# Norm scale and offset folded into the feed-forward weights, and semaphore counts set by four engines instead of five

### What does this kernel compute?

```python
x = x + attention(shift_token(x)) @ wo          # 8 heads of 64, local window of 128
h = shift_token(x)
h = (h - h.mean(-1)) / sqrt(h.var(-1) + 1e-05) * lg + lb
h = h @ w1 + b1                                  # 256 -> 2 * 682
a, g = split(h, 2)
x = x + (a * gelu(g)) @ w2 + b2
...
x = x + 0.5 * stack(layernorm(x))
x = x + state_space(layernorm(x))
x = x + 0.5 * stack(layernorm(x))
```

### What was edited?

The scale multiplies the rows of w1 while its halves are made, once for each layer and stack. The offset goes through w1 into the bias: TensorE makes 11 columns of 128 rows, each from two one-column matmuls, and VectorE adds them to b1; this is done once for each layer, for the first ahead of the first stack and for the second between the trip ahead of the loop and the loop. ScalarE then copies the transposed tile once, rounded, and VectorE subtracts that from the PSUM tile itself. VectorE no longer raises semaphores; the four others raise a quarter each.

```diff
         def start_counts(engine, part):
-            for nme in names[part::5]:
+            for nme in names[part::4]:
                 engine.sem_inc(S[nme], START)
             engine.sem_inc(started, 1)
-            engine.wait_ge(started, 5)
+            engine.wait_ge(started, 4)
...
# tensor
+            def bias_rows(l):
+                pe.wait_ge(S["raw_1"], START + 64 * (l + 1))
+                pe.wait_ge(S["const_loaded"], START + CONSTANTS)
+                starts = [c * P for c in range(HC - 1)] + [HFULL + c * P for c in range(HC - 1)] + [MIX]
+                for n, o in enumerate(starts):
+                    for k in range(KT):
+                        ins = nc.tensor.matmul(ACC[:, n:n + 1], w1_raw[:, k, o:o + P], small_raw[:, l, LB + k:LB + k + 1],
+                                               start=(k == 0), stop=(k == KT - 1))
+                ins.then_inc(S["b1_psum"], 1)
...
             def stack(b):
+                if b == 0:
+                    bias_rows(0)
...
                 for j in range(QW):
                     step(b, 0, j, False)
+                if b == 0:
+                    pe.wait_ge(S["rinvT_sb"], START + QW)
+                    bias_rows(1)
+                    pe.wait_ge(S["b1_done"], START + LAYERS)
...
# scalar
             def hi_1(n):
-                split_hi(w1_raw[:].rearrange("p k n -> p (k n)"), w1[0][:].rearrange("p k n -> p (k n)"), "raw_1", 64 * n, "rest_hi")
+                act.wait_ge(S["raw_1"], START + 64 * n)
+                act.wait_ge(S["const_loaded"], START + CONSTANTS)
+                for k in range(KT):
+                    ins = nc.scalar.activation(w1[0][:, k, :], w1_raw[:, k, :], ACT.Copy,
+                                               scale=small_raw[:, (n - 1) % LAYERS, LG + k:LG + k + 1])
+                ins.then_inc(S["rest_hi"], 1)
...
             def hidden_in(f):
                 act.wait_ge(S["hT_psum"], START + f + 1)
-                for dst in (hT[0], hTf):
-                    for k in range(KT):
-                        ins = nc.scalar.activation(dst[:, k, :], S_BANK[0][:, k * 2 * P:(k + 1) * 2 * P], ACT.Identity,
-                                                   bias=small[:, LB + k:LB + k + 1], scale=small[:, LG + k:LG + k + 1])
-                ins.then_inc(S["hT_f"], 1)
+                nc.scalar.activation(hT[0][:].rearrange("p k t -> p (k t)"), S_BANK[0][:], ACT.Copy).then_inc(S["hT_hi"], 1)
...
# vector
-            start_counts(dve, 3)
+            dve.wait_ge(started, 4)
...
             def lo_1(n):
-                split_lo(w1_raw[:].rearrange("p k n -> p (k n)"), [a[:].rearrange("p k n -> p (k n)") for a in w1], "rest_hi", 3 * n - 1, "rest_ready")
+                dve.wait_ge(S["rest_hi"], START + 3 * n - 1)
+                for k in range(KT):
+                    ins = V_.scalar_tensor_tensor(w1[1][:, k, :], w1_raw[:, k, :], small_raw[:, (n - 1) % LAYERS, LG + k:LG + k + 1],
+                                                  w1[0][:, k, :].bitcast(F32), ALU.mult, ALU.subtract)
+                ins.then_inc(S["rest_ready"], 1)
+
+            def bias_out(l):
+                dve.wait_ge(S["b1_psum"], START + l + 1)
+                b1 = small_raw[:, l, :]
+                parts = ((slice(0, P), B1A, 0, HC - 1), (slice(0, P), B1G, HC - 1, HC - 1),
+                         (slice(0, HD), B1A + HC - 1, 2 * HC - 2, 1), (slice(HD, P), B1G + HC - 1, 2 * HC - 2, 1))
+                for rows_, o, c, n in parts:
+                    ins = V_.tensor_tensor(b1[rows_, o:o + n], ACC[rows_, c:c + n], b1[rows_, o:o + n], ALU.add)
+                ins.then_inc(S["b1_done"], 1)
+                dve.wait_ge(S["b1_done"], START + l + 1)
...
             def hidden_low(f):
-                dve.wait_ge(S["hT_f"], START + f + 1)
-                V_.tensor_tensor(hT[1][:], hTf, hT[0][:].bitcast(F32), ALU.subtract).then_inc(S["hT_ready"], 1)
+                dve.wait_ge(S["hT_hi"], START + f + 1)
+                V_.tensor_tensor(hT[1][:].rearrange("p k t -> p (k t)"), S_BANK[0][:], hT[0][:].rearrange("p k t -> p (k t)").bitcast(F32),
+                                 ALU.subtract).then_inc(S["hT_ready"], 1)
```

More of the change, by code:

```diff
@@ L66 @@
 SMALL = B1G + HC
+CONSTANTS = 16 * (3 + LAYERS * (6 + 1 + 2 + 2 + 2))
 def pair_heads(hp):
@@ L225, in macaron_program @@
             x1s_loaded0 x1s_loaded1
-            stats_done mv_done var_done rstd_done hn_done hT_psum hT_f hT_hi hT_ready ga_psum gelu_done gf_done gg_hi gg_ready
+            stats_done mv_done var_done rstd_done hn_done hT_psum hT_hi b1_psum b1_done hT_ready ga_psum gelu_done gf_done gg_hi gg_ready
             w2_out x2_half bias_added x2_done xres_loaded0 xres_loaded1 out_done0 out_done1 u_stored0 u_stored1 out_stored0 out_stored1
@@ L314, in stack @@
                     sp.wait_ge(S["const_done"], START + 1)
+                if b:
+                    sp.wait_ge(S["b1_done"], START + LAYERS)
                 load_weights(0)
@@ L335, in stack @@
                     sp.wait_ge(S[name], START + (2 * b + 1) * per)
+                if b == 0:
+                    sp.wait_ge(S["b1_done"], START + 1)
                 load_weights(1)
@@ L1283, in stack @@
             def stack(b):
+                if b == 0:
+                    bias_out(0)
                 V_.tensor_copy(small[:], small_raw[:, 0, :]).then_inc(S["small_done"], 1)
@@ L1298, in stack @@
                     step(b, 0, j, False)
+                if b == 0:
+                    bias_out(1)
                 with dve.Fori(1, TRIPS) as i:
@@ L1563, in _ @@
                 input_norm()
-            dve.wait_ge(S["const_loaded"], START + 16 * (3 + LAYERS * (6 + 1 + 2 + 2 + 2)))
+            dve.wait_ge(S["const_loaded"], START + CONSTANTS)
             for l in range(LAYERS):
@@ L1584, in _ @@
             H2 = HD // 2
-            start_counts(pool, 4)
+            start_counts(pool, 3)
             def fold(x, xs, slot, loads, factors):
```

### What does the profiler show before the change?

One profiled execution on the slowest core, in us unless ns is written; L12 is line 12 of the kernel. 1 busy time (PEld: TensorE's weight loads), 2 busy tenths in 40 slices (PEclk: granted clock), 3 DMA queues, 4 the chain that ended last, 5 costly groups with the idle time before them and its releaser, 6 DMA issues.

```text
span 3533.2 us, 75290 instructions
## 1 busy us (share of the span) xinstructions
PE 3049.7 (86%) x22822; PEld 2603.8 (74%) x22822; DVE 2590.7 (73%) x7725; ACT 2247.2 (64%) x5315; POOL 1932.9 (55%) x1954
## 2 busy tenths in 40 slices
PE   0899999988999999577877775999999999999997
PEld 0788888877888888545555553788888888888887
DVE  4777777776777777388888886777777777777774
ACT  1677777777777777322222223788787777878784
POOL 1556655655566555344454443556566555666664
PEclk9999999999999999778888887999999999999998
DMA  6111111111111111100000003011111111111111
GB/s 199 44 34 39 33 33 33 34 33 33 33 34 36 40 33 33 60 8 19 25 31 19 19 19 122 25 33 36 39 36 33 33 33 33 42 37 36 35 33 42
DMA packets 177055, 138.94 MB, mean 39 GB/s; under 512 B 27411, under 2 KB 173606, under 8 KB 176934
## 3 DMA queue, kind: packets, MB, share of 16 engines
q1 hardware_dynamic: 170544, 136.95, 12.3%
q10 hardware_dynamic: 6390, 0.81, 0.2%
HBM read 83.17 MB, written 46.14 MB: 37 GB/s over the span
## 4 chain that ended last, share of the span: by engine, by line
PE 63%; DVE 14%; ACT 9%; issue 8%; POOL 3%; DMA 1%; SPq 1%; DVEq 0%; POOLq 0%; ACTq 0%; PEldq 0%
PE QK L468 12%; PE SC L468 11%; PE TP L468 10%; PE VB L468 4%; PE OB L468 4%; PE OB L619 4%; PE SC L587 3%; PE SC L595 3%; PE TP L587 3%; PE TP L595 2%; DVE hT_lo L1165 2%; ACT probs L914 2%; ACT pT L921 2%; ACT hT_hi L882 2%; PE VB L488 2%
## 5 line engine op out<-in xcount | busy, mean ns | idle before, releaser
L914 ACT ACTIVATE probs<-probs,neg_maxima 128x256 f32<-128x256 f32 x1024 | 506.8, 497 | 69.5 <-DVE neg_maxima L1197 68.2
L1634 POOL TENSOR_TENSOR gg_lo<-gf,gg_hi 128x256 fp32r<-128x256 f32 x320 | 235.9, 737 | 379.5 <-ACT gg_hi L901 379.5
L468 PE MATMUL SC<-hT_hi,w_hi 128*128 128x256 f32 x1024 | 301.1, 294 | 86.7 <-DVE hT_lo L1165 86.7
L1172 DVE SCALAR_TENSOR_TENSOR gf<-SC,small,gl 128x256 f32<-128x256 f32 x256 | 117.7, 478 | 236.5 <-ACT gl L894 236.5
L468 PE MATMUL SC<-hT_lo,w_hi 128*128 128x256 f32 x1024 | 290.2, 283 | 0.0
L468 PE MATMUL SC<-hT_hi,w_lo 128*128 128x256 f32 x1024 | 289.9, 283 | 0.0
L619 PE MATMUL OB<-pT,V 128*64 128x128 f32 x4096 | 254.1, 277 | 26.0 <-ACT pT L921 26.0
L468 PEld LDWEIGHTS SC<-hT_hi,w_hi 128*128 128x128 f32 x1024 | 196.9, 192 | 100.3 <-issue 86.0
L1600 POOL TENSOR_TENSOR inv_norm<-sq_sums_clipped,halfpow 128x8 f32<-128x8 f32 x130 | 213.8, 1644 | 92.2 <-DVE sq_sums_clipped L1130 89.4
L619 PEld LDWEIGHTS OB<-pT,V 128*64 128x64 f32 x4096 | 223.2, 138 | 50.3 <-ACT pT L921 42.3
L894 ACT ACTIVATE gl<-SC,small 128x256 f32<-128x256 f32 x256 | 121.7, 475 | 179.9 <-PE SC L468 179.2
(11 more groups left out here) (268 smaller groups left out, 11288.8 us busy)
## 6 DMA issues: line engine op xcount, KB each, us to landing
u_in<-u_dram SPq DMA_DIRECT2D x136, 128.0 KB, 2.1
u_dram<-x SPq DMA_DIRECT2D x64, 256.0 KB, 2.1
u_shift<-u_dram SPq DMA_DIRECT2D x136, 64.0 KB, 2.3
rope_raw<-in_rope SPq DMA_DIRECT2D x136, 64.0 KB, 2.2
xres<-in_x SPq DMA_DIRECT2D x32, 256.0 KB, 2.7
mid<-xres SPq DMA_DIRECT2D x32, 256.0 KB, 2.1
xres<-mid SPq DMA_DIRECT2D x32, 256.0 KB, 2.6
out<-xres SPq DMA_DIRECT2D x32, 256.0 KB, 2.1
```

The source lines that it names most:

```text
L468: ins = nc.tensor.matmul(out, left[a], right[c], start=(first and n == 0), stop=(last and n == 2))
L914: ins = nc.scalar.activation(probs[:, hp, hh, :], probs[:, hp, hh, :], ACT.Exp, bias=neg_maxima[:, h:h + 1], scale=-1.0, accum_out=rowsum[ ...
L1634: G.tensor_tensor(gg[1][:, c, :], gf[:, c % 2, :], gg[0][:, c, :].bitcast(F32), ALU.subtract).then_inc(S["gg_ready"], 1)
```

### How long did it take before?

| | |
|---|---|
| time, median of 3 runs | 3531.84 us (3528.21 to 3545.98) |
| profiled execution | 3535.07 us, span 3533.2 us |
| TensorE matmul busy | 3049.7 us (86%) |
| VectorE busy | 2590.7 us (73%) |
| ScalarE busy | 2247.2 us (64%) |
| GpSimd busy | 1932.9 us (55%) |
| chain that ended last | PE 63%, DVE 14%, ACT 9%, issue 8%, POOL 3% |
| mean granted TensorE clock | 0.947 of full speed |

### Faster or slower?

The edit saved 1.1% of the run time.

The changed kernel takes 3494.59 us (median of 4 runs, 3492.97 to 3497.94) against 3530.03 us for the kernel before (median of 4): a ratio of 0.9893, 95% interval 0.9867 to 0.9918, so 1.1% faster. The forecast was 3505 us, 3478 to 3530. Single runs of one kernel differ by up to some 30 us (the kernel before: 3525.5 to 3556.9 us in the runs beside the experiments).

What follows compares the result with a forecast made beforehand. TensorE's waits for the hidden tile's low half were taken to bound the loop; 35 us from loop steps plus 8 us from exposed tiles made 43, about 33 kept, less 6 for added work, 27: 3505 us, range 3478 to 3530.

Steps and rivals of the forecast that it cites:

- the waits for the hidden tile's low half bound the loop: Trip loop: TensorE's in-order stream sets the pace, waiting twice a trip for the low half, 101.0 us in all.
- The loop's gain: Third step of each trip: 1.05 to 1.2 us from less VectorE idling and a shorter subtraction; 30 steps, some 35 us.
- the exposed tiles: Four hidden tiles at the ends of the stacks: about 2 us gained at each, 8 us.
- a quicker ScalarE buys nothing at the first step: First subtraction of a trip: 0.68 us, begun only after VectorE's stretched 1.09 us clip, so no gain there.
- the subtraction would be shorter because one operand lies in PSUM: VectorE's hidden-tile subtraction: reading PSUM, it should stay at 0.67 to 0.69 us like a same-shape product, against median 1.44.
- the first bias set: Start, ahead of the first stack: 22 single-column products run while TensorE waits for the input norm; no cost counted.
- The second set: Between first trip and loop: 22 single-column products cost 3 us, up to 6, plus about 2 us handover to VectorE.
- the counts move the time by less than a microsecond: Semaphore counts, shifted from VectorE to the other four engines: effect of less than a microsecond.
- The route to the other side: Loop: TensorE only arrives early at a later wait, nothing kept, second bias set stalls first trip; 3538 us, slower 0.07.
- Keeping 33 of 43 us: Whole kernel: of 43 us gained about 33 stay, since later waits in the step take some back.

### Why was the prediction right: the gain was sized small, and two losses were not seen?

**The main cause.** The changed kernel is 35 us faster (3530.03 to 3494.59 us) because the hidden tile's low half is ready sooner, and two losses of the same change take part of that back. The new hidden-tile path alone, with scale and offset left out and everything else as before, took the profiled span from 3533.2 to 3466.1 us: -67.1 us (-53 us by the medians, 3531.24 to 3478.56 us, whose runs spread over 22 us). Against it stand the two losses: the bias products, which put the first hidden tile 18.1 us later (17.3 us of that came back when they were left out, though the time of that kernel as a whole, 3506.86 us, was no shorter, as its state-space block took 27 us longer), and a stall of VectorE at the head of its trip loop, which left the first stack and appeared in the second. With VectorE's semaphore counts alone taken out of the kernel before, it was gone and the first stack gained 44.6 us (1294.7 to 1250.1 us); in the changed kernel it costs the second stack 61.3 us (1272.3 us, 1211.0 us with VectorE's instructions moved by 24). The sum, -67.1 + 18.1 - 44.6 + 61.3 = -32.3 us, stands against -39.5 us measured between the two spans; the 7 us that are left lie mainly in the first stack, where a shorter tile path and a missing stall together save 5 us more than the sum of each alone. Without the stall the old tile path has 15 of that stack's 16 first-step subtractions stretched in place of 11, the new one has none; that this makes up the 5 us was not tested.

**That the waits for the hidden tile's low half bound the loop, and that shortening them would pay: right.** TensorE's wait for it fell from 101.0 to 34.8 us, and the tile path alone brought all of that (33.7 us).

**The loop's gain, put at 35 us and 8 us for the exposed tiles: too small.** The tile path alone shortened 14 loop trips by 25.2 us in the first stack and by 22.8 us in the second, 48 us; the last three tiles of each stack gave 8.0 and 7.3 us, and the tail another 1.6 us. In the trips without a stall the mechanism had nearly the size foreseen for it: 80.03 us a trip fell to 78.69 us, 1.3 us where 1.05 to 1.2 us was said. The step of the sum that failed is that a quicker ScalarE buys nothing at the first step. In the first stack the first step's subtractions were stretched too, to 1.33 to 1.38 us in eight of 16 trips, where VectorE had waited 0.33 to 0.37 us for ScalarE; the one trip that the estimate was read from (0.68 us) did not show it. 47 of the 64 subtractions were above 1 us.

**That the subtraction would be shorter because one operand lies in PSUM: the duration came, and the reason is true but is not what the trips needed.** It lasts 0.68 to 0.69 us in all 64 instances. But with a second ScalarE pass and both operands in SBUF it lasts 0.68 us in the median as well, and trips are as long, 80.1 against 80.0 us. What counted there is that ScalarE is done before VectorE arrives: then the subtraction starts ahead of GpSimd's sum and not behind it. Two 128x512 passes (1.09 us) are short enough for that; four 128x256 passes (1.94 us) left VectorE idle for 0.31 us, and it came 0.37 us behind GpSimd. Only in four of the 64 instances did the operand decide, at the switch of weights and at the last tile of each stack: 0.81 to 1.73 us from SBUF against 0.69 us from PSUM, at the last tile with the same GpSimd instruction begun 0.08 us ahead in both kernels. The Trainium skill's page SBUF — State Buffer, section "SBUF: two separate sides", says that a VectorE instruction with two SBUF inputs and a GpSimd instruction share a port pair as an exclusive lock, where the GpSimd instruction reads SBUF, and that the first to start has it for its whole length. Both orders in these traces agree in kind: VectorE first, 0.68 us and GpSimd 1.80 in place of 1.27; GpSimd first, VectorE 1.44.

**That the first bias set would run while TensorE waits for the input norm: wrong, and the dearest step missed in the added work.** It was forecast at nothing. TensorE has an older wait ahead of its stack code, for the constants that VectorE releases after the input norm; the change's diff doesn't show that line. So the 44 records of 9.5 us start at 70.19 us, VectorE stands idle 9.7 us for them before it can split the weights, and the first projection comes 11.2 us later. The second set, forecast at 3 to 6 us and 2 for the handover, took 6.3 us and 1.0 for the handover, 7.3 us in all: inside the 5 to 8 us said. Together the first hidden tile came 18.1 us later where 6 was subtracted.

**That the counts move the time by less than a microsecond: true of the counting and wrong of the kernel.** VectorE's 32 instructions fewer shift its code. With the counts alone changed, and 32 increments put back between the stacks, the first stack lost its stall and took 1250.1 us against 1294.7, the second 1235.0 against 1240.5. In the whole change the stall only moved to the other stack, at a higher price there: 16.7 us worse on balance, which the prediction had nowhere. The Trainium skill's page Runtime: NRT & Kernel Launch, section "Instruction fetch mechanics", says that a taken branch whose target isn't in the two-page window that the engine holds forces a fetch of that page before work goes on. The traces agree in kind: a stall of 2.3 to 3.8 us stands at the head of the loop in the 14 trips that a backward branch leads into and not in the one entered from above, and it comes and goes with 24 or 32 instructions that do nothing. That the stall is such a fetch is inferred; no trace here records a fetch, and no run shows at which instruction a page ends. Each stack also has one stall of 2.4 to 3.7 us in the trip ahead of its loop, in the kernel before, the changed one and the moved ones alike; it wasn't looked into.

**The route to the other side,** that TensorE would only arrive early at a later wait, did not happen: the 66 us less of waiting came out as 67 us less of span where nothing else was changed. Keeping 33 of 43 us was too cautious.

So the total, 3494.6 us for a forecast of 3505, was so near partly by luck, as errors cancelled: about 24 us of gain more than foreseen in the tile path (67 against 43, and 34 against the 33 kept) and 7 us of interplay on the one side, 12 us more of bias cost and 17 us lost by the stall's move on the other.

### What carries over to other kernels?

Before a change to an engine's loop is judged, look for "issue" time at the head of its loop in each stage and compare the same loop elsewhere in the program: here a stall of 3.4 to 4.8 us a trip came and went with a few dozen instructions that do nothing, and moving VectorE's code by 24 increments was worth more (1.6% by the medians, 3494.59 to 3439.26 us) than the change itself. Work that is "hidden in the wait at the start" has to be checked against every wait that stands ahead of it in that engine's program, those that the diff doesn't show too. And an instruction that another engine's can stretch gains most from being early: coming 0.4 us sooner, just ahead of GpSimd's sum and not just behind it, saved 0.76 us of stretching. Where it can't be early, an operand in PSUM kept it short: 0.69 against 1.73 us.

### What did the runs show of the hardware?

The one-column f32 products take long for what they compute: 22 of them are 44 records in 9.52 us at the start and 6.32 us later, 0.43 and 0.29 us for each product, while eight 128x128 transposes took 1.03 us.

The state-space block took 808.2 us in the changed kernel and 835.3 us in the one without bias products, with the same instructions in it. Two groups of matmuls in it differ in opposite directions (line, count, busy, mean ns, between 1500 and 2060 us), first in the changed kernel:

```profile
L743 PE MATMUL SC<-kT,u_shift 128*128 128x512 f32 x112 | 75.8, 813 | 5.7 <-POOL kT L1761 5.7
...
L473 PE MATMUL QK<-wqkv_hi,hT_hi 128*128 128x512 f32 x114 | 52.0, 456 | 0.0
```

then in the other:

```profile
L473 PE MATMUL QK<-wqkv_hi,hT_hi 128*128 128x512 f32 x110 | 61.6, 560 | 0.0
L737 PE MATMUL SC<-kT,u_shift 128*128 128x512 f32 x109 | 58.8, 664 | 2.4 <-POOL kT L1751 2.4
```

The projection goes from 456 to 560 ns while the masked product goes from 813 to 664 ns. Stretches of 90 us in the middle of the block have a granted clock of 0.82 to 0.87 of full speed in both kernels, so the clock's mean doesn't tell them apart. TensorE's waits do: between 1450 and 2100 us it waited for one product of VectorE (engine line, for what: us, times, longest)

```profile
PE TP L749 <- DVE qk L1480: 85.5, 32, 3.4
```

in the changed kernel and

```profile
PE TP L743 <- DVE qk L1470: 126.1, 32, 7.3
```

in the other. What sets which of the two ways the block takes was not tried and stays open.
